# Expert weights by DMA, a product on GpSimd, and a threshold search with two-step updates and a tile that changes engines

## The edit

- The expert weights are no longer spread by a matmul of each unit. Once `combT` is there, 16 DMAs copy each of its rows to 64 partitions (`combination`, 8 tiles of 128x1024, in buffers of the attention stage).
- A unit's second product moves from VectorE to GpSimd, with `combination` as its factor. The last pack's two units, of the shared expert, have none. `gated` now tells that the first product is done, and releases TensorE's next products; the down product waits for GpSimd's result.
- Bank 5 of the accumulator memory, which the removed matmul used, now holds three small tables of the search (`few`, `biti`, two parts of `want`).
- While the search is in the bits 0 to 22, the update of a group of one tile (7, and 4) has two operations instead of three: count minus want gives +0.5 or -0.5, which is scaled and added to the candidate.
- Tile 2 is counted by VectorE in the 11 rounds from 2 on that have no unit, and by ScalarE in the other 20.

```diff
--- before.py
+++ after.py
@@ -283,40 +283,60 @@
     return P * t * (t + 1) // 2
 
+SEARCH_BITS = 31
+UNIT_AT = [2 + n * (SEARCH_BITS - 2) // (2 * PACKS) for n in range(2 * PACKS)]
+
+
 class Selection:
 
-    BITS = 31
-    ACT_1, ACT_2, DVE_1, DVE_2 = GROUPS = [[7], [6, 5, 2], [4], [3, 1]]
-    ON_ACT = GROUPS[:2]
-    COLUMN = {t: i for i, t in enumerate(sum(GROUPS, []))}
-    FIRST_STEPS = 2
+    BITS = SEARCH_BITS
+    GROUPS = ACT_1, ACT_2, DVE_2, DVE_1 = [7], [6, 5, 2], [3, 1], [4]
+    SHARED = 2
+    SHARED_ON_DVE = tuple(b for b in range(2, SEARCH_BITS) if b not in UNIT_AT)
+    ON_ACT = [ACT_1, ACT_2]
+    COLUMN = {t: i for i, t in enumerate(ACT_1 + ACT_2 + DVE_2 + DVE_1)}
+    EXACT_BITS = 24
 
     def __init__(self, nc, m, step, cand_ready, act_counted):
         self.nc, self.m, self.step = nc, m, step
-        self.cand_ready = dict(zip(map(tuple, self.GROUPS), cand_ready))
-        self.act_counted = dict(zip(map(tuple, self.ON_ACT), act_counted))
+        self.cand_act1, self.cand_act2, self.cand_dve2, self.cand_dve1 = cand_ready
+        self.counted_act1, self.counted_act2 = act_counted
         self.steps = 0
-
-    def columns(self, group):
-        return slice(self.COLUMN[group[0]], self.COLUMN[group[-1]] + 1)
-
-    def act_count(self, act, group, bit):
-        nc, m = self.nc, self.m
-        act.wait_ge(self.cand_ready[tuple(group)], bit + 1)
-        for t in group:
-            i = self.COLUMN[t]
-
-            nc.scalar.activation(m.junk[:, joff(t):joff(t) + P * (t + 1)], m.pen[:, t, 0:P * (t + 1)], ACT.Sign,
-                                 bias=m.candf[:, i:i + 1], scale=-1.0,
-                                 accum_out=m.count[:, i:i + 1]).then_inc(self.act_counted[tuple(group)], 1)
+        self.few, self.biti, self.want = m.search_few, m.search_bit, m.search_want
+
+    def shared_on_dve(self, bit):
+        return bit in self.SHARED_ON_DVE
+
+    def columns(self, group, bit):
+        i, j = self.COLUMN[group[0]], self.COLUMN[group[-1]] + 1
+        if self.shared_on_dve(bit):
+            if group == self.ACT_2:
+                j -= 1
+            elif group == self.DVE_2:
+                i -= 1
+        return slice(i, j)
+
+    def wait_shared(self, eng, bit):
+        eng.wait_ge(self.cand_dve2 if bit and self.shared_on_dve(bit - 1) else self.cand_act2, bit + 1)
+
+    def act_count(self, act, t, counted):
+        nc, m, i = self.nc, self.m, self.COLUMN[t]
+        nc.scalar.activation(m.junk[:, joff(t):joff(t) + P * (t + 1)], m.pen[:, t, 0:P * (t + 1)], ACT.Sign,
+                             bias=m.candf[:, i:i + 1], scale=-1.0, accum_out=m.count[:, i:i + 1]).then_inc(counted, 1)
 
     def act_bit(self, act, bit):
-        for group in self.ON_ACT:
-            self.act_count(act, group, bit)
+        act.wait_ge(self.cand_act1, bit + 1)
+        self.act_count(act, 7, self.counted_act1)
+        act.wait_ge(self.cand_act2, bit + 1)
+        self.act_count(act, 6, self.counted_act2)
+        self.act_count(act, 5, self.counted_act2)
+        if not self.shared_on_dve(bit):
+            self.wait_shared(act, bit)
+            self.act_count(act, self.SHARED, self.counted_act2)
 
     def add(self, ins):
         ins.then_inc(self.step, 1)
@@ -325,51 +345,74 @@
 
     def dve_start(self, dve):
         nc, m = self.nc, self.m
+        nc.vector.tensor_copy(self.want, m.want[:, 0:2, :]).then_inc(self.step, 1)
+        self.steps += 1
         n = self.add(nc.vector.memset(m.few[:], float(2 ** (self.BITS - 1))))
         dve.wait_ge(self.step, n)
-        for group in self.GROUPS:
-            c = self.columns(group)
-            nc.vector.tensor_copy(m.cand[:, c], m.few[:, c]).then_inc(self.cand_ready[tuple(group)], 1)
-
-    def dve_count(self, dve, group, bit):
+        for group, ready in ((self.ACT_1, self.cand_act1), (self.ACT_2, self.cand_act2), (self.DVE_2, self.cand_dve2),
+                             (self.DVE_1, self.cand_dve1)):
+            c = self.columns(group, -1)
+            nc.vector.tensor_copy(m.cand[:, c], m.few[:, c]).then_inc(ready, 1)
+
+    def dve_count(self, t):
+        nc, m, i = self.nc, self.m, self.COLUMN[t]
+        return self.add(nc.vector.tensor_scalar(m.junk[:, joff(t):joff(t) + P * (t + 1)], m.pen[:, t, 0:P * (t + 1)],
+                                                m.candf[:, i:i + 1], 0.0, ALU.is_lt, ALU.add, accum_out=m.count[:, i:i + 1]))
+
+    def by_halves(self, group, bit):
+        return len(group) == 1 and bit + 2 <= self.EXACT_BITS
+
+    def wait_counted(self, dve, group, bit, counted):
+        if group == self.ACT_1:
+            dve.wait_ge(self.counted_act1, bit + 1)
+        elif group == self.ACT_2:
+            dve.wait_ge(self.counted_act2, 3 * (bit + 1) - sum(b <= bit for b in self.SHARED_ON_DVE))
+        else:
+            dve.wait_ge(self.step, counted)
+
+    def dve_update(self, dve, groups):
+
         nc, m = self.nc, self.m
-        dve.wait_ge(self.cand_ready[tuple(group)], bit + 1)
-        for t in group:
-            i = self.COLUMN[t]
-            n = self.add(nc.vector.tensor_scalar(m.junk[:, joff(t):joff(t) + P * (t + 1)], m.pen[:, t, 0:P * (t + 1)],
-                                                 m.candf[:, i:i + 1], 0.0, ALU.is_lt, ALU.add,
-                                                 accum_out=m.count[:, i:i + 1]))
-        return n
-
-    def dve_update(self, dve, groups):
-
-        nc, m = self.nc, self.m
+        ready = {7: self.cand_act1, 6: self.cand_act2, 3: self.cand_dve2, 4: self.cand_dve1}
         done = []
         for group, bit, counted in groups:
-            c = self.columns(group)
-            if counted is None:
-                dve.wait_ge(self.act_counted[tuple(group)], len(group) * (bit + 1))
+            c = self.columns(group, bit)
+            self.wait_counted(dve, group, bit, counted)
+            if self.by_halves(group, bit):
+                done.append(self.add(nc.vector.tensor_scalar(self.few[:, c], m.count[:, c], m.want[:, 0, c], -0.5, ALU.is_lt,
+                                                             ALU.add)))
             else:
-                dve.wait_ge(self.step, counted)
-            done.append(self.add(nc.vector.tensor_tensor(m.few[:, c], m.count[:, c], m.want[:, 0, c], ALU.is_ge)))
+                want = self.want[:, 1 if group == self.DVE_2 else 0, c]
+                done.append(self.add(nc.vector.tensor_tensor(self.few[:, c], m.count[:, c], want, ALU.is_ge)))
         for k, (group, bit, _) in enumerate(groups):
-            c = self.columns(group)
+            c = self.columns(group, bit)
             value, following = float(2 ** (self.BITS - 1 - bit)), float(2 ** (self.BITS - 2 - bit)) if bit < self.BITS - 1 else 0.0
             dve.wait_ge(self.step, done[k])
-            done[k] = self.add(nc.vector.tensor_scalar(m.biti[:, c], m.few[:, c], value, following, ALU.mult, ALU.add))
+            if self.by_halves(group, bit):
+                nc.vector.scalar_tensor_tensor(out=m.cand[:, c], in0=self.few[:, c], scalar=value, in1=m.cand[:, c], op0=ALU.mult,
+                                               op1=ALU.add).then_inc(ready[group[0]], 1)
+            else:
+                done[k] = self.add(nc.vector.tensor_scalar(self.biti[:, c], self.few[:, c], value, following, ALU.mult, ALU.add))
         for k, (group, bit, _) in enumerate(groups):
-            c = self.columns(group)
-            dve.wait_ge(self.step, done[k])
-            nc.vector.tensor_tensor(m.cand[:, c], m.cand[:, c], m.biti[:, c],
-                                    ALU.bitwise_xor).then_inc(self.cand_ready[tuple(group)], 1)
+            if not self.by_halves(group, bit):
+                c = self.columns(group, bit)
+                dve.wait_ge(self.step, done[k])
+                nc.vector.tensor_tensor(m.cand[:, c], m.cand[:, c], self.biti[:, c],
+                                        ALU.bitwise_xor).then_inc(ready[group[0]], 1)
 
     def dve_bit(self, dve, bit, between=None):
 
-        n = self.dve_count(dve, self.DVE_1, bit)
+        dve.wait_ge(self.cand_dve1, bit + 1)
+        n = self.dve_count(4)
         self.dve_update(dve, [(self.ACT_1, bit, None)] + ([(self.DVE_2, bit - 1, self.last)] if bit else []))
         if between:
             between()
-        self.last = self.dve_count(dve, self.DVE_2, bit)
+        if self.shared_on_dve(bit):
+            self.wait_shared(dve, bit)
+            self.dve_count(self.SHARED)
+        dve.wait_ge(self.cand_dve2, bit + 1)
+        for t in self.DVE_2:
+            self.last = self.dve_count(t)
         self.dve_update(dve, [(self.DVE_1, bit, n), (self.ACT_2, bit, None)])
 
     def dve_finish(self, dve):
@@ -448,23 +491,28 @@
 
-    with signals(nc, "pack0 pack1 dv topk_step combT_turned "
+    with signals(nc, "pack0 pack1 dv topk_step combT_turned row0 row1 row2 row3 row4 row5 row6 row7 gated "
                      "combT_ready gates_ready silu_ready hidden_ready used_pack out_done out_ready "
```

(43 more changed lines are left out.)

## The computation

```python
# layer 0, pruned attention: per row i, keep the eff_k keys with the least accumulated penalty FF
S = jnp.maximum(att[:, 0], 0.0)
S = jnp.where(keepS[None], S, 0.0)
S_shifted = jnp.roll(S, 1, axis=-2).at[:, 0, :].set(0.0)
FF = jnp.cumsum(S_shifted, axis=-2)
att = att - FF[:, None]
memory_budget = max(1, int(T * ratio))           # ratio 0.2, T 1024
FF_mod = jnp.where(causal[None], FF, jnp.inf)
sorted_idx = jnp.argsort(FF_mod, axis=-1)
eff_k = jnp.minimum(memory_budget - 1, i + 1)
sel = i[None, :] < eff_k[:, None]
...
att = jnp.where(keep[:, None], att, neg_inf)
y = jax.nn.softmax(att, axis=-1) @ v
# layer 0, experts: 16 experts of 64 hidden channels, the best 8 of each token, and a shared one
combine = jnp.sum(jax.nn.one_hot(topk_idx, E, dtype=xf.dtype) * topk_w[..., None], axis=1)
g = jnp.einsum('nd,edh->neh', xf, w_gate)
u = jnp.einsum('nd,edh->neh', xf, w_up)
y = jnp.einsum('neh,ehd->ned', jax.nn.silu(g) * u, w_down)
routed = jnp.einsum('ned,ne->nd', y, combine)
shared = jax.nn.silu(xf @ sw_gate) * (xf @ sw_up) @ sw_down
```

## Baseline

| | |
|---|---|
| time, median of 3 runs | 813.21 us (811.55 to 813.22) |
| the profiled execution's own time, and its span | 811.77 us, 810.0 us |
| spans of the eight cores | 802.6 to 810.0 us, granted TensorE clock 0.819 to 0.826 of full speed |
| TensorE matmuls, busy | 643.6 us (79%) |
| VectorE, busy | 502.8 us (62%) |
| ScalarE, busy | 431.2 us (53%) |
| GpSimd, busy | 73.5 us (9%) |
| L313, ScalarE's counts, 124 of them | 114.2 us, mean 924 ns |
| L339, VectorE's counts, 93 of them | 62.5 us, mean 697 ns |

### Profiler output for the unedited kernel

One profiled execution on the slowest core, in us unless ns is written; L12 is line 12 of the kernel. 1 busy time (PEld: TensorE's weight loads), 2 busy tenths in 40 slices (PEclk: granted clock), 3 DMA queues, 4 the chain that ended last, 5 costly groups with the idle time before them and its releaser, 6 DMA issues. The chain is left out here.

```text
span 810.0 us, 15794 instructions; the slowest of 8 cores (802.6 to 810.0 us)
## 1 busy us (share of the span) xinstructions
PE 643.6 (79%) x5976; PEld 414.3 (51%) x5976; DVE 502.8 (62%) x1643; ACT 431.2 (53%) x1000; POOL 73.5 (9%) x113
## 2 busy tenths in 40 slices
PE   4788878865799999999999994775555589667884
PEld 2422222243466767676676653474444267534773
DVE  3589999998866666766666615584313455334642
ACT  2599999995555555555646502324321345334442
POOL 1000000001100000000000001010000422013310
PEclk9977776777899999999999996686555677788885
DMA  4210000000000000000000002000000100030000
GB/s 85 50 27 26 14 26 14 14 20 1 1 12 2 10 11 2 11 1 12 1 2 1 2 0 71 16 2 4 3 4 2 31 1 2 0 115 1 1 1 7
DMA packets 11483, 12.24 MB, mean 15 GB/s; under 512 B 4360, under 2 KB 8848, under 8 KB 11408
## 3 DMA queue, kind: packets, MB, share of 16 engines
q1 hardware_dynamic: 11408, 11.23, 5.3%
HBM read 11.09 MB, written 0.13 MB: 14 GB/s over the span
## 5 line engine op out<-in xcount | busy, mean ns | idle before, releaser
L885 ACT ACTIVATE prob<-prob,nmax 128x512 f32<-128x512 f32 (+7 forms) x128 | 97.7, 765 | 46.9 <-DVE nmax L811 46.9
L811 DVE CUSTOM_DVE_ANT_0 prob<-ps,pen 128x512 f32<-128x512 f32 (+7 forms) x128 | 90.6, 754 | 43.3 <-PE ps L732 43.3
L313 ACT ACTIVATE yT<-pen,cand 128x1024 bf16<-128x1024 f32 (+1 forms) x124 | 114.2, 924 | 1.8 <-DVE cand L332 1.0
L754 PE MATMUL ps<-ident,prob 128*128 128x128 f32 x576 | 81.0, 282 | 14.0 <-DVE pack L798 9.7
L754 PEld LDWEIGHTS ps<-ident,prob 128*128 128x128 f32 x576 | 61.7, 141 | 31.5 <-DVE pack L798 10.7
L822 DVE COPY pT<-ps 128x512 f32<-128x512 f32 (+1 forms) x104 | 65.9, 638 | 18.1 <-PE ps L754 16.4
L339 DVE TENSOR_SCALAR_CACHE_REDUCE yT<-pen,cand 128x640 bf16<-128x640 f32 (+2 forms) x93 | 62.5, 697 | 0.4
L687 POOL COPY w<-rsum 128x128 f32<-128x128 f32 (+1 forms) x48 | 21.8, 455 | 428.2 <-DVE rsum L828 428.2
L732 PE MATMUL ps<-kT,qT 64*128 64x512 f32 (+3 forms) x192 | 41.4, 553 | 7.7 <-DVE nmax L811 4.7
L895 ACT ACTIVATE pT<-ps 128x512 f32<-128x512 f32 (+1 forms) x72 | 38.9, 552 | 14.0 <-PE ps L754 14.0
L555 PE MATMUL ps<-hid,pack 128*128 128x512 f32 x36 | 29.1, 901 | 21.8 <-DVE hid L481 21.7
(11 more groups left out here) (367 smaller groups left out, 1255.8 us busy)
## 6 DMA issues: line engine op xcount, KB each, us to landing
pack<-in_packs SPq DMA_DIRECT2D x9, 256.0 KB, 2.7
wqkv<-in_wqkv SPq DMA_DIRECT2D x2, 768.0 KB, 6.0
srelu<-in_rope SPq DMA_DIRECT2D x2, 512.0 KB, 3.8
wst<-in_qkv_packs SPq DMA_DIRECT2D x4, 192.0 KB, 2.3
wqkv<-in_qkv_packs SPq DMA_DIRECT2D x4, 192.0 KB, 2.4
w<-in_w SPq DMA_DIRECT2D x2, 341.0 KB, 3.0
xp<-in_x SPq DMA_DIRECT2D x1, 512.0 KB, 4.6
wprojT<-in_wprojT SPq DMA_DIRECT2D x1, 512.0 KB
```

The source lines that it names most:

```text
L313: nc.scalar.activation(m.junk[:, joff(t):joff(t) + P * (t + 1)], m.pen[:, t, 0:P * (t + 1)], ACT.Sign, bias=m.candf[:, i:i + 1], scale=-1. ...
L754: ins = nc.tensor.transpose(o, src, m.ident[:])
L811: nc.vector.tensor_tensor_reduce(m.prob[:, n % 2 * 2 + h, at:at + w], m.psf[:, o:o + w], m.pen[:, t, 0:w], 1.0, 3.0e38, ALU.add, ALU.min, ...
L885: nc.scalar.activation(x, x, ACT.Exp, bias=m.nmax[:, q:q + 1], scale=-1.0, accum_out=m.esum[:, q:q + 1]).then_inc(probs_ready, 1)
```

## Timing with the edit

Slower: a run takes 13.5% more time than it did.

The changed kernel takes 923.15 us (median of 4 runs) where the kernel before takes 812.94: the ratio is 1.1352, with an interval of 1.132 to 1.1385. The forecast was 806 us, in a range of 802 to 811. It missed by 117 us, and on the wrong side.

A forecast was written before the change was run, and what follows sets the result against it. The prediction took ScalarE and VectorE, both full in the threshold search, as the bound. 6.6 us minus 2 handed back plus 2.5 of idling gave about 7 us, passed on whole: 806 us, range 802 to 811.

The forecast's parts named there:

- The sum: Threshold search: 6.6 us less on ScalarE, minus 2 handed back, plus 2.5 of idling, about 7 us gained.
- The experts' chain has room for a slower product on GpSimd: Experts' units beside the search: a unit comes only every 1.6 rounds, so the slower GpSimd product fits; no cost given.
- The strongest way to the other side: Search: GpSimd's products, sharing memory with VectorE's counts, delay VectorE about 1 us each; 16 us lost, about 816 us; slower 0.11.
- 7 were forecast for the rest of the change: Whole kernel: the forecast gain of about 7 us, from the search; the forecast had no separate figure for the rest.
- tile 2's eleven moved counts: Search rounds without a unit: tile 2 goes to VectorE, 11 x 0.60 = 6.6 us less on ScalarE.
- The 2 us that were to be handed back in rounds without a unit: Search rounds without a unit: VectorE becomes the later engine and hands back 2 us of ScalarE's gain.
- The stage's gain was passed on in the main: After the search: the gain of about 7 us was to be passed on whole to the later stages.

## Review

### Why the prediction was wrong

**The main cause.** The change lost 110 us because each of its 16 copies reads all of its 256 KB out of one memory partition. Such a copy takes up to 9.6 us (256 KB in 9.6 us is 27 GB/s), the 16 together 142 us (from 47.6 to 189.3). They stand in the one queue ahead of the next load of weights, which went out at 172.83 us where it had gone out at 62.55. TensorE waited 99.0 us for it, and ScalarE, whose program has the experts' SiLU between the counts of the search, waited 107.2 us for that, after 11.2 us for the late rows of the first pack: 118.4 us together. The search took 237.1 us instead of 127.1. With copies of as many bytes to the same places, each out of 64 partitions of another tile, the kernel took 805.09 us, 0.9933 of the kernel before; with them out of one partition of yet another tile, and each of their 64 reads beginning 48 bytes after the one before, 922.09 us. The narrow source is the cause, not the number of bytes, the destination, the packet or the reading of the same 4 KB again.

Why one partition is read so slowly, no run shows. The traces give the rates alone: 27 GB/s from one source partition; 41 to 53 GB/s only in the three places where the copies passed from partition 3 to 4, from 7 to 8 and from 11 to 12; 163 and 177 GB/s out of 16 partitions, where the copies read partitions 0 to 15 and 16 to 31 in turn with several in flight; and 224 and 228 GB/s out of 64.

**The step that failed.** The sum had no term for the copies at all: it counted the removed matmul and the moved product, and took the weights' new way to GpSimd as free, "The experts' chain has room for a slower product on GpSimd". The room was there for the product of 1.27 us, not for its operand. Sixteen copies of 256 KB are 4.2 MB. Taken one after another like the pack loads in the profile before (256 KB landing after 2.7 us), they would be 43 us by this estimate, from 47.6 to some 91 us, in a queue whose next load was due at 62.55 us; that alone asked for a look at the order of the queue. The pace of a one-partition source stood in no row of the trace before.

**The strongest way to the other side was another one.** The rival that the prediction named was that GpSimd's products hold VectorE's counts up by about 1 us each. Without the copies, 16 products of 1.27 us ran beside the search, and VectorE's count of 640 elements took 873 ns, against 877 before. VectorE lost nothing; ScalarE's count of 1024 elements took 1153 ns against 1137.

**Where the sum was right.** Without the copies the kernel took 804.17 us against 809.68 for the kernel before beside it, a ratio of 0.9921 (0.9891 to 0.9951), so 5.5 us less where 7 were forecast for the rest of the change. In the trace of that run the counts run from 41.6 to 160.1 us, 118.5 instead of 127.1, 8.6 us less; tile 2's eleven moved counts are 11 x 0.60 = 6.6 of it. The 2 us that were to be handed back in rounds without a unit were not: ScalarE was busy 40.00 of 40 us, and VectorE, without its second products, kept up. The stage's gain was passed on in the main: the mean of the eight cores fell from 805.3 to 797.8 us, by 7.5. The time is that of the slowest core, which fell by 5.5 (the interval reaches from 4 to 9 us). Its granted clock was 0.811 on average in these runs, against 0.825 before; that this is why it gained less is not shown.

**Two losses of like size.** When the load of each pack was issued ahead of its own rows, with the copies as slow as before, the kernel took 862.82 us. That is 53 us above the kernel before beside it, where the change lost 110. So about 57 us of the loss were the order of the queue, a load behind 12 copies that were not due before it (the search alone fell from 237.1 to 176.5 us). The other 59 us, from 804.17 us without the copies to 862.82, were the copies' pace: the rows of a pack take two copies, some 18 us, and a pack's two units are due every 13 us (127.1 us x 29/31 for nine packs), so ScalarE waited anew for each pack, eight times in all and 57.9 us together. In the changed kernel the load issued at 172.83 us landed after 17.2 us, at 190.0, just behind the last copy (163.2 + 26.1 = 189.3 us), where such a load took 2.6 before. The issuing queue itself stood still too: eight copies took 69.88 us to issue.

### What to carry to other kernels

When work moves from an engine to a DMA, put the DMA into the sum as a term of its own: bytes, the number of partitions that it reads, its place in the queue, and when the next transfer behind it is due. Spreading one row over many partitions by a DMA went here at the pace of its one source partition, 27 GB/s, where 64 source partitions gave 228; the matmuls that spread it were busy 25.6 us for all 18 units (36 instructions of 797 ns, which overlap), on an engine that had time (busy 32.18 us of 40 from 80 us on the earlier trace rows). In a stage where two jobs share the engines' programs, a late operand of the job that doesn't matter stops the one that does: here the late rows and the late pack of the experts held ScalarE, and with it the search, for 118.4 us.

### What the runs showed of the hardware

- DMA engines that were busy 0.90 to 0.94 of the time moved only 29 to 35 GB/s with copies out of one partition each; out of 64 they moved 228 GB/s at a share of 1.04. The busy share told that a transfer was under way, not that it was fast.
- Reads of one partition that begin 48 bytes apart were no faster than the same 4 KB read 64 times: 9.49 us against 9.59 for the median issue of the last eight copies.
- With copies out of partition 0, 1, 2 and so on in turn, about three in flight, the rate was 20 to 32 GB/s in stretches of 4 us, and 41 to 53 only at the passage to the fifth, ninth and thirteenth partition. Why there, no run shows.
- A product of two 128x512 f32 tiles in memory took GpSimd 1.26 to 1.27 us, about 1.8 times the 0.69 of VectorE's second product (which had one factor in the accumulator memory), and did not slow VectorE's counts of 640 elements (873 ns, 877 before).
